# Residual, layer norm and scaling of the first half of the tokens moved into the last head units; feed-forward front in two halves; gate rows and decay tables stored in the first turns

**Profile.** The page is one execution under the profiler, slowest core; times in us unless marked ns, Lnnn a source line. Parts: engine busy times, 40 slices in busy tenths (PEclk is TensorE's granted clock), DMA queues, the critical chain, the costliest instruction groups (busy, mean ns, idle before and its releaser), DMA issues. The chain is left out here.

```text
span 1029.1 us, 55586 instructions
## 1 busy us (share of the span) xinstructions
PE 968.2 (94%) x21864; PEld 611.9 (59%) x21864; DVE 809.5 (79%) x2136; ACT 630.9 (61%) x1942; POOL 330.3 (32%) x369
## 2 busy tenths in 40 slices
PE   6876999999999999999999999999999865999997
PEld 4444666666666666666666666666666644444446
DVE  4764889889899899988888898898888616577672
ACT  3534677777777776777777777677776631432320
POOL 2023253444434444443443444444343310000000
PEclk9887999999999999999999999999999965999999
DMA  5324333434344333333344433334334310255641
GB/s 178 107 91 171 111 108 113 118 121 119 121 124 124 126 109 108 108 120 118 121 118 128 131 119 112 108 108 114 121 121 126 94 47 21 87 172 187 194 160 41
DMA packets 100689, 121.57 MB, mean 118 GB/s; under 512 B 28560, under 2 KB 60688, under 8 KB 100528
## 3 DMA queue, kind: packets, MB, share of 16 engines
q1 hardware_dynamic: 100656, 121.10, 38.4%
HBM read 115.68 MB, written 5.38 MB: 118 GB/s over the span
## 5 line engine op out<-in xcount | busy, mean ns | idle before, releaser
L537 POOL TENSOR_TENSOR KQ<-dec,Q 128x256 f32<-128x256 f32 x256 | 221.3, 880 | 470.7 <-DMA dec<-decay_dram 218.6
L1245 PE MATMUL pX<-hT,wh 128*128 (+1 forms) x512 | 253.2, 618 | 2.3 <-DVE Vr L938 2.3
L988 DVE TENSOR_TENSOR KQ<-dec,K 128x512 f32<-128x512 f32 (+1 forms) x256 | 178.7, 708 | 4.4 <-DMA dec<-decay_dram 3.5
L1245 PEld LDWEIGHTS pX<-hT,wh 128*128 128x128 f32 x512 | 90.3, 196 | 73.1 <-issue 73.0
L715 ACT COPY M<-pM 128x128 f32<-128x128 f32 x128 | 34.0, 266 | 160.2 <-PE pM L1378 160.0
L1378 PEld LDWEIGHTS pM<-X,A 32*32 32x32 f32 x4096 | 44.1, 107 | 77.5 <-issue 73.8
L938 DVE SCALAR_TENSOR_TENSOR Vr<-pX,cw,Vr 128x510 f32<-128x510 f32 (+2 forms) x96 | 71.2, 741 | 5.8 <-ACT Vr L639 2.5
L938 DVE SCALAR_TENSOR_TENSOR Qr<-pX,cw,Qr 128x510 f32<-128x510 f32 (+2 forms) x96 | 70.8, 737 | 3.9
L938 DVE SCALAR_TENSOR_TENSOR Kr<-pX,cw,Kr 128x510 f32<-128x510 f32 (+2 forms) x96 | 71.0, 739 | 1.5 <-issue 0.3
L1343 PEld LDWEIGHTS pW<-KQ 128*32 128x32 f32 x4096 | 45.8, 113 | 40.3 <-issue 30.6
L1766 DVE TENSOR_TENSOR hw<-rl,cwb 128x1024 f32<-128x1024 f32 x32 | 39.2, 1224 | 33.7 <-ACT rl L1676 33.5
(11 more groups left out here) (226 smaller groups left out, 1994.2 us busy)
## 6 DMA issues: line engine op xcount, KB each, us to landing
dec<-decay_dram SPq DMA_DIRECT2D x256, 256.0 KB
wh<-Wh_dram SPq DMA_DIRECT2D x128, 128.0 KB, 2.4
cwb<-route_dram SPq DMA_DIRECT2D x32, 512.0 KB, 3.9
wo<-Wo_dram SPq DMA_DIRECT2D x32, 128.0 KB
w<-w_dram SPq DMA_DIRECT2D x64, 64.0 KB, 2.0
decay_dram<-lev SPq DMA_DIRECT2D x4, 512.0 KB, 5.2
decay_dram<-lev SPq DMA_DIRECT2D x1, 2048.0 KB, 15.9
cw<-cw_dram SPq DMA_DIRECT2D x96, 2.0 KB, 5.3
```

What stands on the lines that cost most here:

```text
L537: pool.tensor_tensor(later(KQ[:, lv, 1, :], s), later(dec[:, lv, :], s), later(Q[:, :], s), ALU.mult).then_inc(s_qscaled, 1)
L988: dve.tensor_tensor(to, f, of, ALU.mult).then_inc(s_scaled, 1)
L1245: last = pe.matmul(ps, wh[:, w, c, :], columns_of(u, c), start=c == 0, stop=c == DC - 1)
```

**Timings so far.**

| | us |
|---|---|
| median of 3 runs | 1032.57 (1030.48 to 1032.74) |
| profiled execution, its own time | 1031.11 |
| its span | 1029.1 |
| last `add_rows` of unit 31 ends | 851.4 |
| VectorE multiply by the gate rows, from 851.76 | 2.29 |
| VectorE add to `x`, from 854.08 | 2.29 |
| VectorE normalize, 8 blocks, from 861.76 | 2.67 |
| TensorE turns 16 tiles, 862.32 to 865.97 | 3.65 |
| VectorE routing, first step to last, 873.16 to 885.45 | 12.29 |
| broadcast loads of the token weights are issued, from | 892.96 |

**Reference program.**

```python
sa, ca, ga, sb, cb, gb = (mod[:, k] for k in range(6))        # mod = silu(c) @ wmod, one row per sequence
ga = (2 * (ga >= 0) - 1) * jnp.maximum(jnp.abs(ga), 0.25)     # gb likewise
h = _layernorm(x) * (1 + ca) + sa
x = x + ga * attention(h)                                     # recurrence over 256 tokens, 16 heads
h = _layernorm(x) * (1 + cb) + sb
x = x + gb * ffn(h)                                           # router top 8 of 32, experts, shared expert
```

**Patch.**

- `gate_half(0)` (multiply by the gate rows, add to `x`, for blocks 0 to 3) runs on VectorE inside unit 30's `query_scale`; statistics and normalize of these blocks run inside unit 31's `take` steps; GpSimd takes their power in its last turn.
- The feed-forward block does the rest by halves: blocks 0 to 3 are turned, their logits and their `fc1` are multiplied, then blocks 4 to 7.
- The gate rows are turned by TensorE at the start, copied by ScalarE, stored as four contiguous pieces in the third turn, and read back (1 MB) before the last three turns. Before, they were stored by slow strided transfers behind the last weights.
- The 2 MB store of the second half of the decay tables is issued before the loads of the sync engine's third turn and not behind them; the wait for it stays behind them.

```diff
@@ sync engine, attention
                         if late:
+                            sp.wait_ge(s_gTc, 3)
+                            for k in range(2):
+                                for c in range(DC):
+                                    r = (6 * k + c) * B
+                                    sp.dma_start(gate_dram[k, :, c * P:(c + 1) * P], gt[r:r + B, :]).then_inc(s_gates, 16)
+                            sp.wait_ge(s_stored[0], 48)
...
                     for i in range(-3, 0):
+                        if i == -1:
                             sp.wait_ge(s_lev, 2 * LEVELS)
                             sp.dma_start(decay_dram[P:2 * P, :, :], lev[:, :, TU:]).then_inc(s_stored[0], 16)
-                            sp.wait_ge(s_stored[0], 48)
                         body(*units(i), late=i == -1)
...
+                    sp.wait_ge(s_gates, 64)
+                    sp.dma_start(gates[:, :, :, :].rearrange("p k b n -> p (k b n)"),
+                                 gate_dram.rearrange("k b n -> (k b n)").unsqueeze(0).to_broadcast([P, 2 * B * D]))\
+                      .then_inc(s_gates, 16)
                     for i in range(UNITS - 3, UNITS):
                         body(*units(i))
...
-                    for k, r in enumerate((4, 10)):
-                        for c in range(DC):
-                            sp.dma_start(gate_dram[k, :, c * P:(c + 1) * P].rearrange("b p -> p b"), modT[:, r + c, :],
-                                         allow_slow_non_contiguous=True).then_inc(s_gates, 16)
@@ GpSimd, out_norm
+                        if c[0] is None and c[1] == UNITS - 1:
+                            pool.wait_ge(s_ln2, 3)
+                            pool.tensor_tensor(rstd[:, 0:4], veps[:, 0:4], halfs[:, 0, 0:4], ALU.pow).then_inc(s_rstd, 1)
@@ ScalarE, first unit, behind square_q
+                        act.wait_ge(s_gT, 3)
+                        act.copy(gt[:, :], pA[0:8 * B, 0:P]).then_inc(s_gTc, 1)
@@ VectorE, take
+                        if c[0] is None and c[1] == UNITS - 1:
+                            if k == 0:
+                                statistics(dve, s_ln2, 0)
+                            elif k == 2:
+                                normalize(dve, 0, 1)
@@ VectorE, new, called in query_scale of unit 30
+                    def gate_half(hf):
+
+                        h = slice(4 * hf, 4 * hf + 4)
+                        g = gates[:, 0, 2 * hf:2 * hf + 2, :].unsqueeze(2).to_broadcast([P, 2, 2, D])
+                        a4 = attn[:, h, :].rearrange("p (b u) f -> p b u f", u=2)
+                        dve.wait_ge(s_gates, 80)
+                        dve.tensor_tensor(a4, a4, g, ALU.mult).then_inc(s_x1, 1)
+                        dve.wait_ge(s_x1, 2 * hf + 1)
+                        dve.tensor_tensor(x[:, h, :], x[:, h, :], attn[:, h, :], ALU.add).then_inc(s_x1, 1)
+                        dve.wait_ge(s_x1, 2 * hf + 2)
@@ TensorE, start
+                    pe.wait_ge(s_mod, 2)
+                    pe.wait_ge(s_lev, 2 * LEVELS)
+                    pe.transpose(pA[0:8 * B, 0:P], modT[:, 4:12, :].rearrange("p j b -> p (j b)"), ident).then_inc(s_gT, 1)
@@ VectorE, feed-forward
-                    dve.wait_ge(s_gates, 80)
-                    add_in(dve, 0, attn[:, :, :], slice(0, NB), s_x1, 1)
-                    dve.wait_ge(s_x1, 2)
...
-                    modulate_1(dve, 1, 6)
+                    add_in(dve, 0, attn[:, 4:8, :], slice(4, 8), s_x1, 3)
+                    dve.wait_ge(s_x1, 4)
+                    statistics(dve, s_ln2, 1)
+                    modulate_1(dve, 1, 6, (0, 1))
+                    normalize(dve, 1, 1)
+                    modulate_1(dve, 1, 6, (2, 3))
@@ TensorE, feed-forward
-                    pe.wait_ge(s_x1, 2)
-                    turn_in(pe, 1)
+                    turn_in(pe, 1, range(0, 4))
                     pe.wait_ge(s_fw, 6 * 16)
-                    for n in range(NB):
-                        modulated(pe, 1, n // 2 + 1)
-                        for c in range(DC):
-                            last = pe.matmul(pA[:, n * E:(n + 1) * E], hT[:, c, n * P:(n + 1) * P], gw[:, c, :],
-                                             start=c == 0, stop=c == DC - 1)
-                    last.then_inc(s_lg, 1)
                     for hf in range(2):
+                        if hf:
+                            turn_in(pe, 1, range(4, 8))
+                        for n in range(4 * hf, 4 * hf + 4):
+                            modulated(pe, 1, n // 2 + 1)
+                            for c in range(DC):
+                                last = pe.matmul(pA[:, n * E:(n + 1) * E], hT[:, c, n * P:(n + 1) * P], gw[:, c, :],
+                                                 start=c == 0, stop=c == DC - 1)
+                        if hf:
+                            last.then_inc(s_lg, 1)
                         for c in range(DC):
                             last = pe.matmul(pX[:, hf * HALF:(hf + 1) * HALF], fc1[:, c, :],
                                              hT[:, c, hf * HALF:(hf + 1) * HALF], start=c == 0, stop=c == DC - 1)
```

More of the change, by code:

```diff
@@ L114, in build @@
         s_lev, s_gT, s_gTc, s_gps, s_gates = (sem(n) for n in ("s_lev", "s_gT", "s_gTc", "s_gps", "s_gates"))
+        s_x1, s_ln2 = sem("s_x1"), sem("s_ln2")
         s_stored = [sem(f"s_stored{k}") for k in range(2)]
@@ L128, in statistics, with normalize @@
             dve.tensor_scalar(veps[:, h], mv[:, h, 1], LN_EPS, None, ALU.add).then_inc(done, 1)
-        def normalize(dve, hf):
-            dve.wait_ge(s_rstd, hf + 1)
+        def normalize(dve, hf, base=0):
+            dve.wait_ge(s_rstd, 2 * base + hf + 1)
             for n in range(4 * hf, 4 * hf + 4):
@@ L323, in build @@
             gT = hb("gT", [P, TU])
+            gt = hb("gt", [8 * B, P])
             f1, gu, gv, gr = ((KQ[:, k + 2, 0, :], ser[:, k, :]) for k in range(4))
@@ L485, in body @@
                         if late:
-                            sp.wait_ge(s_lev, 2 * LEVELS)
-                            sp.dma_start(decay_dram[P:2 * P, :, :], lev[:, :, TU:]).then_inc(s_stored[0], 16)
+                            sp.wait_ge(s_gTc, 3)
[3 more added lines that the diff above has]
+                                    sp.dma_start(gate_dram[k, :, c * P:(c + 1) * P], gt[r:r + B, :]).then_inc(s_gates, 16)
                             sp.wait_ge(s_stored[0], 48)
@@ L494, in _ @@
                     for i in range(-3, 0):
+                        if i == -1:
+                            sp.wait_ge(s_lev, 2 * LEVELS)
+                            sp.dma_start(decay_dram[P:2 * P, :, :], lev[:, :, TU:]).then_inc(s_stored[0], 16)
                         body(*units(i), late=i == -1)
@@ L502, in _ @@
                         sp.dma_start(t, d[n].rearrange("(c p) n -> p c n", p=P)).then_inc(s_fw, 16)
-                    sp.wait_ge(s_mod, 2)
-                    for k, r in enumerate((4, 10)):
-                        for c in range(DC):
-                            sp.dma_start(gate_dram[k, :, c * P:(c + 1) * P].rearrange("b p -> p b"), modT[:, r + c, :],
-                                         allow_slow_non_contiguous=True).then_inc(s_gates, 16)
[L508 to L511, removed]
                     sp.dma_start(gbias[:, :], d["gate_bias"].to_broadcast([P, E])).then_inc(s_fw, 16)
@@ L1056, in query_scale @@
                         dve.tensor_tensor(ms[:, :], t2[:, :], t2[:, :], ALU.mult).then_inc(s_qn, 1)
+                        if c[0] is None and c[1] == UNITS - 2:
+                            gate_half(0)
                     def mean_square(c):
@@ L1451, in turn_values @@
                         if b[0] is None and b[1] == 0:
-                            pe.wait_ge(s_lev, 2 * LEVELS)
+                            pe.wait_ge(s_gTc, 3)
                         if not looped(b):
@@ L1604, in build @@
             PS = (pM[:, 2 * HALF:], pW)
-            s_x1, s_ln2, s_lg, s_sig, s_rt, s_cwt, s_cwc, s_cwd, s_xl, s_xlc = (
-                sem(n) for n in ("s_x1", "s_ln2", "s_lg", "s_sig", "s_rt", "s_cwt", "s_cwc", "s_cwd", "s_xl", "s_xlc"))
+            s_lg, s_sig, s_rt, s_cwt, s_cwc, s_cwd, s_xl, s_xlc = (
+                sem(n) for n in ("s_lg", "s_sig", "s_rt", "s_cwt", "s_cwc", "s_cwd", "s_xl", "s_xlc"))
             s_win, s_cin, s_up, s_rl, s_cm, s_hw, s_dn = (
@@ L1655, in _ @@
                     pool.memset(zero[:, :], 0.0).then_inc(s_z0, 1)
-                    pool.wait_ge(s_ln2, 3)
-                    pool.tensor_tensor(rstd[:, :], veps[:, :], halfs[:, 0, :], ALU.pow).then_inc(s_rstd, 1)
+                    pool.wait_ge(s_ln2, 6)
+                    pool.tensor_tensor(rstd[:, 4:8], veps[:, 4:8], halfs[:, 0, 4:8], ALU.pow).then_inc(s_rstd, 1)
                 @block.scalar
@@ L1782, in _ @@
                 def _(pe):
-                    pe.wait_ge(s_x1, 2)
-                    turn_in(pe, 1)
+                    turn_in(pe, 1, range(0, 4))
                     pe.wait_ge(s_fw, 6 * 16)
```

(10 more changed lines are left out.)

**Outcome.** Faster: a run takes 1.2% less time than it did.

The changed kernel takes 1016.09 us (median of 20 runs, 1013.33 to 1022.07); the kernel before takes 1030.3 in 20 runs made with them (1020.5 to 1034.0). The ratio is 0.9878, 95% interval 0.986 to 0.9895: faster by 1.2%, or 12.6 us of 1030.3; the two medians lie 14.2 us apart. The time lies under the range that was given.

What follows compares the result with a forecast made beforehand. It took the kernel to be bound, where the change acts, by a serial VectorE-then-TensorE chain through the seam. 5.5 us from the earlier turn plus 2.0 net at the start made 7.5 us: 1025.1 us, between 1020.5 and 1030.0.

Steps and rivals of the forecast that it cites:

- 5.5 in the seam between the two blocks: Seam after unit 31: the turn of the routing weights comes 5.5 us earlier, and everything behind it moves with it.
- 2.0 at the start: First units: moving the 2 MB store to about 59 us nets 2.0 us, after 0.3 lost to added turn and copy.
- the first logits: TensorE in the seam: logits of the first four blocks start at about 856.5 and take 3.4 us.
- the first half of fc1: TensorE in the seam, after the first logits: takes 3.4 us at its pace of before, until 863.4.
- the second logits: TensorE in the seam, blocks 4 to 7: run 866.0 to 869.5 against 872.6 before.
- half of fc1 at its pace of before: TensorE in the seam: half of fc1 taken as 3.4 us, from 872.45 to 878.5 for both halves before.
- The step that the added work costs nothing inside the units: Units 30 and 31: gating, adding and statistics fall into idle time of VectorE, so they should cost nothing.
- the gap of 5.46 us: VectorE idle time in the last units, to take about 2.3 us of gating and adding at no cost.
- The second gap, 4.50 us: VectorE idle time in the last units, to take some 2 us of statistics at no cost.
- the strongest way to the other side: Store and 1 MB read delay loads by 5 and 4 us, low clock eats 3: 1037 us; slower given 0.06.

**Why the forecast had the direction right and the size too small.**

The forecast was 7.5 us (5.5 in the seam between the two blocks, 2.0 at the start), 1025.1 us in a range from 1020.5 to 1030.0. Measured was a ratio of 0.9878 (0.986 to 0.9895), 12.6 us, and 1016.09 us.

The main cause is the work by halves: VectorE gates, adds, takes statistics of and normalizes four of the eight blocks inside the last two units, and TensorE starts on these four while VectorE does the rest. The changed kernel took 1018.08 us, and the same kernel with the halves undone 1025.04 when measured beside it, 7.0 us more (6.4 by the ratios). Everything else in the change gave 4.2 us there (1025.04 against 1029.21 of before, ratio 0.9953, 0.9924 to 0.9981), and 2.9 us in another series (1023.21 against 1026.13, ratio 0.9976, whose interval 0.9943 to 1.0009 reaches past 1). Of that the new way of storing the gate rows is the part that shows: alone, with the read of the rows left at the old place, it gave 3.4 us (1022.77 against 1026.13, ratio 0.9962, interval 0.9932 to 0.9992).

By the traces the forecast's 7.5 us become 7.5 - 2.0 (the start, not shown) + 1.4 (the seam, 6.9 and not 5.5) + 3.4 (from unit 28 to unit 31, 75.66 before and 72.22 and 72.24 in two traces of the changed kernel) = 10.3 us. The changed kernel gained 12.6 and 11.1 us in its two series; the rest is not assigned to a stage.

- **The step that failed: the sum had no term for what left the queue near the end.** The forecast priced the work that was added to the last two units, at nothing, and did not ask what the strided stores of the gate rows, which the change removes there, were doing. In the kernel before they were issued from 815.83 us, and the read that waits for them was issued at 828.34:

```profile
815.83 3.95 SPq L506 DMA_DIRECT2D gate_dram<-modT  x4
828.34 0.33 SPq L509 DMA_DIRECT2D gates<-gate_dram  x1
```

  In these 12.5 us TensorE stood 2.16 and 1.61 us with "issue" named as the cause, and then ran unit 31's projection at the lower clock, in 3.48 us and not 1.88. The stretch from unit 30's to unit 31's gated output (VectorE's `Z`, one per unit) was 25.80 and 27.84 us in the two kernels with the strided stores and 18.89 to 21.11 in the seven executions without them. The clock alone does not account for it: over this stretch the granted clock was 0.70 and 0.66 with the stores, and in one kernel without them it was 0.72 and the stretch 21.11 us. With only the gate rows' storing changed, the stretch was 20.01 us, and units 28 to 31 took 71.67 us against 75.66, 4.0 less. So taking the strided stores out of this place is the cause.

  How they cost the time is open. All four move 8 KB together, and no row names a releaser. The pages count 100,689 packets before and 98,609 after, 2,080 fewer for the same 121.57 MB. The Trainium skill, "DMA: Bandwidth & Descriptors", Rules for kernel authors, says that a transfer whose last dimension is strided becomes one descriptor per element; by that rule four stores of 512 floats are an estimated 2048 descriptors, and the packet count agrees within 2%. Between 820 and 824 us the DMA engines were busy for 0.40 of the time at 6 GB/s. While the stores were in flight, one packet of the queue that the profile calls instruction took 2.2 us, and 3.7 us in the other kernel that had them; between 800 and 830 us none took over 1.5 us in the seven executions without them. That fits TensorE standing because its instructions came late. It is not shown: packets of up to 2.7 us stand near 790 us in kernels without the stores too, and no run changed the size of the packets and left the stores in their place.
- **The halves: mechanism right, size short by 1.4 to 1.7 us.** The forecast took 5.5 us off the stretch from unit 31's gated output to the turn of the routing weights; it went from 43.63 us to 36.73 and 36.64, and from 43.88 to 36.64 between the kernels without and with the halves. Counted from the start of VectorE's gating, the first logits were to start at 4.7 us and started at 5.1, the first half of fc1 was to end at 11.6 and ended at 12.1, and the second logits were to start at 14.2 and started at 14.1. The mis-sized term is the second logits, taken at 3.5 us, at the pace of before; the row has 1.94 (1.95 in the other trace), at the higher clock, and fc1 ended at 19.3 and not 20.9. In the kernel before all 32 logit products ran at the lower pace, 6.88 us. A slip in the working did no harm: half of fc1 at its pace of before is 3.0 us and not 3.4, and the trace has 3.55 and 3.45 from start to start, as both halves ran at the lower clock.
- **Which half of the halving pays.** With VectorE's part kept and only TensorE's order of logits and fc1 put back, the stretch was 37.17 us and the time 1019.46 us, against 36.64 and 1018.08. The logits ran at the lower pace throughout, 6.87 us. So by the traces 6.7 of the 7.2 us come from gating, statistics and normalizing four of eight blocks inside units 30 and 31 (6.0 of them are there when the logits start, and 0.75 came with fc1, 5.41 us and not 6.16 as more of it ran at the higher clock), and 0.5 from the split front. The times of six executions each do not resolve the 0.5.
- **The step that the added work costs nothing inside the units: right in outcome, wrong in its reason.** Unit 30 to 31 took 18.98, 19.32 and 20.69 us with it and 18.89 and 20.63 without. But the gap of 5.46 us into which the gating was to fall lay beside TensorE's two stands and goes with the strided stores: with the halves undone and the stores gone, VectorE did not idle before the product into `ms` (the next thing it does with TensorE's result), which started 2.6 to 2.7 us after the gated output. With the gating ahead of it the product started 4.9 us after, 2.2 us later, and the unit took that up, as VectorE idled 1.11 to 2.37 us for TensorE behind it in the kernels without the added work. That it could was luck as far as the forecast goes. The second gap, 4.50 us, was there: 2.95 to 4.60 us without the added work and 1.01 with it.
- **The start: the 2.0 us are not shown, and their reason is wrong.** The forecast put TensorE's stand of 6.01 us near 87 us, beside the 2 MB store issued at 85.66, down to that store. With the store alone moved to 58 us the stand was 6.01 us again and the ratio 1.0012 (0.9975 to 1.0049; the median was 1.9 us lower). The 3.9 us that the changed kernel's trace shows at the start go with the clock: between 66 and 72 us it was granted at 1.00 there and at 0.69 before, and a kernel with the store at its old place also had 1.00 and the early time (108.56 us). Over all nine traces unit 0's gated output comes at 108.08 to 109.84 us in the four with 1.00 in that stretch and at 110.06 to 112.32 in the five with 0.61 to 0.77, and the changed kernel itself is once in either group (108.44 and 110.06). At the same level of clock the kernels with the moved store are earlier by 0.1 to 2.3 us; whether that is the store is open. The Trainium skill, "TensorE: Matmul & The Clock Gate", Part 1, says that the array is throttled by default, that activity releases the throttle, and that the same kernel shows a different number of slow matmuls from run to run; the two traces of the changed kernel agree, with 1.00 and 0.77.
- **The late read of 1 MB**: it was counted only in the strongest way to the other side, at 4 us. Units 28 to 30 took 52.92 to 54.24 us in four traces with the early read, 50.82 and 51.95 in two others with it, and 48.31 to 51.66 in the three with the read at its old place. One pair that differs only in the read gives 2.6 us by the traces and 3.6 by medians with overlapping intervals. A cost of 1 to 4 us is likely; its size stays open, and why two traces escape most of it too.
- **The base**: the forecast started from 1032.57 us, the median of 3 runs; 20 runs gave 1030.3. That is 2.3 us of the miss in the absolute time.

**What to carry over.**

When a diff takes a transfer away or moves it, look at what all engines did while it was in flight, not only at who waited for it: here four stores of 8 KB in all, for which no computing engine waited, went with 6 us more in the last unit and 3.4 us in the kernel. Work for which the data is final early belongs in the idle time of the engine that leads the serial seam; the gain is the length of its chain that leaves the seam, and finer interleaving of the follower added 0.5 us here. Before a gap is filled, ask whether it is still there once the rest of the change is in: the one of 5.46 us was not. And a difference of a few microseconds between two traces is not one between two kernels until a third trace, with the change undone, has it too: put the granted clock of the stretch beside it first.

**What the runs showed of the hardware.**

- Four stores of 2 KB with an element stride took 12.5 us from the first issue to the issue of the read that waits for them, and TensorE stood without a named cause for 3.8 us meanwhile (2.16 and 1.61), and for 3.8 us again (0.96, 1.65 and 1.22) in the other kernel that had them. One packet of the instruction queue took 2.2 and 3.7 us in these two, and none over 1.5 us between 800 and 830 us in the seven executions without such stores.
- TensorE stands 4.95 to 6.01 us near 87 us in all nine traces, wherever the 2 MB store is (6.01 before, 6.01 with the store moved, 5.32 and 5.04 changed, 4.95 with the gate rows alone). In each of them a packet of the instruction queue starts inside the stand, and TensorE goes on 2.3 to 2.7 us after that start (90.3 and 92.81 us in the kernel before). What it waits for was not tested.
- The same kernel differs by 13 to 18 us between executions (1020.5 to 1034.0 in 20 of the kernel before, 1017.18 to 1035.56 in 35 others). Two traces of the changed kernel differ by 1.6 us in the first 110 us, with 1.00 and 0.77 of the clock granted between 66 and 72 us.
